# Two pre-norm layers with attention, a quantised feed-forward and routed experts: order of stacked rows, of expert weight loads, of down-projections and of second sends

**Profile.** One profiled execution on the slowest core, in us unless ns is written; L12 is line 12 of the kernel. 1 busy time (PEld: TensorE's weight loads), 2 busy tenths in 40 slices (PEclk: granted clock), 3 DMA queues, 4 the chain that ended last, 5 costly groups with the idle time before them and its releaser, 6 DMA issues. The chain is left out here.

```text
span 2067.5 us, 33167 instructions
## 1 busy us (share of the span) xinstructions
PE 1646.6 (80%) x12860; PEld 637.6 (31%) x12944; DVE 1183.7 (57%) x2068; ACT 1451.3 (70%) x2503; POOL 227.8 (11%) x255
## 2 busy tenths in 40 slices
PE   5389999999999999532788778887788788860894
PEld 3022222222222222321233233433343233220673
DVE  8699999999999991782354516352444333122112
ACT  4157877877787788202999889997999899960221
POOL 4400000000000000110000000010001033303354
PEclk9589999999999999666999989998999999985897
DMA  4200000000000000411011111111011111102333
GB/s 137 105 3 27 34 34 28 25 25 25 30 35 32 25 5 2 191 54 80 35 47 61 68 55 47 54 67 80 31 47 69 76 62 71 48 1 75 105 102 106
DMA packets 70093, 113.84 MB, mean 55 GB/s; under 512 B 7298, under 2 KB 56392, under 8 KB 64304
## 3 DMA queue, kind: packets, MB, share of 16 engines
q1 hardware_dynamic: 64688, 94.96, 13.0%
q0 software_dynamic: 5248, 16.75, 2.2%
HBM read 73.58 MB, written 37.95 MB: 54 GB/s over the span
## 5 line engine op out<-in xcount | busy, mean ns | idle before, releaser
L729 ACT ACTIVATE probs<-psS 128x512 f32<-128x512 f32 x1024 | 556.4, 596 | 188.3 <-PE psS L633 186.9
L748 DVE TENSOR_REDUCE max_of_halves<-psM 128x2 f32<-128x1024 f32 x512 | 617.7, 1222 | 47.0 <-PE psM L602 17.6
L1362 ACT ACTIVATE exps<-cpsS 128x1024 bf16<-128x1024 f32 x512 | 535.4, 1079 | 17.8 <-PE cpsS L1163 16.2
L1372 ACT ACTIVATE cprobs<-cpsS 128x1024 f32<-128x1024 f32 x256 | 275.5, 1076 | 115.6 <-PE cpsS L1150 106.2
L1163 PE MATMUL cpsS<-rotary_stack 128*128 128x512 bf16 x968 | 287.2, 387 | 86.2 <-ACT exps L1362 76.9
L653 PE MATMUL psO<-probs,plain_v 128*9 128x256 f32 x4096 | 317.3, 382 | 4.9 <-issue 2.3
L602 PE MATMUL psM<-plain_top 64*128 64x512 bf16 x1024 | 212.2, 395 | 40.2 <-DVE max_of_halves L748 22.7
L1146 PE MATMUL cpsS<-rotary_stack 128*128 128x512 bf16 (+3 forms) x740 | 190.6, 332 | 52.6 <-ACT cprobs L1372 33.6
L633 PE MATMUL psS<-plain_top 64*128 64x512 bf16 x1024 | 213.4, 388 | 7.4 <-issue 6.1
L633 PE MATMUL psS<-plain_rest 64*128 64x512 bf16 x1024 | 207.7, 378 | 0.0
L1163 PEld LDWEIGHTS cpsS<-rotary_stack 128*128 128x128 bf16 x1024 | 73.8, 99 | 271.6 <-ACT exps L1362 223.9
(11 more groups left out here) (266 smaller groups left out, 1629.1 us busy)
## 6 DMA issues: line engine op xcount, KB each, us to landing
rotary_stack<-q_parts SPq DMA_DIRECT2D x48, 192.0 KB
rotary_stack<-k_parts SPq DMA_DIRECT2D x48, 192.0 KB
rotary_stack<-q_rot_parts SPq DMA_DIRECT2D x48, 192.0 KB
rotary_stack<-k_rot_parts SPq DMA_DIRECT2D x48, 192.0 KB
plain_top<-q_parts SPq DMA_DIRECT2D x64, 96.0 KB
plain_top<-k_parts SPq DMA_DIRECT2D x64, 96.0 KB
tokens_taken<-sent_rows POOLq DMA_DIRECT2D x4, 1048.0 KB, 7.6
e_x<-tokens_taken SPq DMA_DIRECT2D x16, 262.0 KB, 4.5
```

The lines of the kernel that those rows point to most:

```text
L729: act.activation(pr[n % SLOTS_P][:, h, :], psS[u % RING][:, :], ACT.Exp, scale=SCALE).then_inc(s_e, 1)
L748: dve.tensor_reduce(mh[g % 2][:, :, hh, t, kh:kh + 1].rearrange("p e o -> p (e o)"), psM[n % 2][:, :, :], AX.X, ALU.max).then_inc(s_r, 1)
L1362: act.activation(ex[y_ % EX][:, :, :], psS[n % 3][:, :, :], ACT.Exp, scale=SCALE, accum_out=den[:, at:at + 1]).then_inc(s_e, 1)
L1372: act.activation(pr[quad % 2][:, y_, :, :], psS[n % 3][:, :, :], ACT.Exp, scale=SCALE).then_inc(s_e, 1)
```

**Timings so far.**

| what | us |
|---|---|
| runs | 2067.16, 2067.35, 2069.55 (median 2067.35) |
| profiled execution, its own time | 2069.35 |
| its span, first to last instruction | 2067.5 |
| PE busy | 1646.6 (80%) |
| ACT busy | 1451.3 (70%) |
| DVE busy | 1183.7 (57%) |
| POOL busy | 227.8 (11%) |
| stage of the experts, first issue to end | 1901.14 to 2067.5 |

**Reference program.**

```python
x = x + L0_attn(_layernorm(x))   # 16 heads of 8, softmax over 1024 keys
x = x + L0_ffn(_layernorm(x))    # rows and weights rounded to FP4 in blocks of 16; h = silu(gate) * up; 352 hidden
x = x + L1_attn(_layernorm(x))   # 16 heads: exp(rotated scores), causal, over the sum of exp(plain scores) of all keys
x = x + L1_ffn(_layernorm(x))    # 8 experts, top 2, capacity 512 rows per expert and choice

scores = jax.nn.softmax(xf @ router_w, axis=-1)
expert_weights, top_experts = jax.lax.top_k(scores, TOP_K)
for k in range(TOP_K):
    y = _dispatch_compute(xf, top_experts[:, k].astype(jnp.int32), w1, w2, capacity)
    out = out + y * expert_weights[:, k][:, None]
return out.reshape(sl, bs, hs) + bias
```

**Patch.** Four edits are made together.

- The sources of the stack loads are walked channel by channel (8), and within a channel part by part, in `Plain.top_copies` and `Rotary.copies`. The rows of q's and k's stacks are permuted alike, so each product sums the same terms. The transfers are as many and as large as before.
- A batch's 16 sends are 16 tasks of the plan, each with a cost of 3 units for batches 0 to 2. The order of PE's, DVE's and ACT's labels stays the same, but for the next point. For the last batch only the 8 first choices are sent in the late stage; POOL sends the 8 second choices at the start of the expert stage.
- Where the plan has one bank, `d` is cut in two: `d_head` does tiles 0 and 1, and `d` does tiles 2 and 3 one unit later.
- The 16 expert weight loads go into the four stacks of set 0, which group 14 read last. SP issues them in group 15, once all scores of group 14 are made, in place of the start of the expert stage.

```diff
--- before.py
+++ after.py
@@ top_copies @@
-                        todo.append((to, rows[0:js, g, e, :, :, :].rearrange("j d h n -> j d (h n)")))
+                        todo.append((to, rows[0:js, g, e, :, :, :].rearrange("j d h n -> d j (h n)")))
                     else:
-                        todo.append((to, rows[i, g, e, :, :, :].rearrange("d h n -> d (h n)").unsqueeze(0).broadcast_to(
-                            [js, DH, HG // 2 * N])))
+                        todo.append((to, rows[i, g, e, :, :, :].rearrange("d h n -> d (h n)").unsqueeze(1).broadcast_to(
+                            [DH, js, HG // 2 * N])))
@@ Rotary.copies @@
-                    todo.append((to, rows[:, g, :, :]))
+                    todo.append((to, rows[:, g, :, :].rearrange("a d n -> d a n")))
                 else:
-                    todo.append((to, rows[i, g, :, :].unsqueeze(0).broadcast_to([PARTS, DH, HG * N])))
+                    todo.append((to, rows[i, g, :, :].unsqueeze(1).broadcast_to([DH, PARTS, HG * N])))
@@ paced @@
-        now = max(now, at)
-        order.append((now, label))
+        if label[0] != "send":
+            now = max(now, at)
+        if label[0] == "d" and banks == 1:
+            order.append((now, ("d_head",) + label[1:]))
+            now += 1.0
+        order.append((begin if label[0] == "send" else now, label))
         left.remove(t)
-    return order
+    return sorted(order, key=lambda x: x[0])
@@ choice_tasks @@
-    tasks.append((("send", b), "other", 0.5, [("ps", b)], first))
+    earlier = [("ps", b)]
+    for k, i in [(k, i) for k in range(2 if b < B - 1 else 1) for i in range(TB)]:
+        tasks.append((("send", b, k, i), "other", 3.0 if b < B - 1 else 0.2, earlier, first))
+        earlier = [("send", b, k, i)]
@@ late_phase, PE @@
+            def down(n, cc, tiles, to):
+                for i in tiles:
+                    wait_kept(pe, ("h", n, cc * TC + i))
+                    for j, (at, width) in enumerate(FC):
+                        ins = pe.matmul(to[:, i * P:(i + 1) * P], ht[0:width, i, j, :], wd[0:width, j, :],
+                                        start=(j == 0), stop=(j == 2))
+                return ins
...
+                if kind == "d_head":
+                    begun.add(whole)
+                    down(n, label[2], range(TC // 2), to)
+                    return
...
+                    ins = down(n, label[2], range(TC // 2 if label in begun else 0, TC), to)
@@ late_phase, SP @@
+                    if u == 1 and g == G - 1:
+                        sp.wait_ge(s_s, g * U)
+                        experts.load(sp)
@@ expert_phase, POOL @@
+            for i in range(TB):
+                send_row(p, pool, send, slots, B - 1, 1, i, s_sent)
             for s in range(NS):
@@ expert_phase, SP @@
             sp.dma_start(bt[:, :], bias.rearrange("a b d -> (a b) d").broadcast_to([P, D])).then_inc(s_b, 16)
-            for e in range(E):
-                sp.dma_start(a[:, e, :], w1[e, :, :]).then_inc(s_we[share[e]], 16)
-                sp.dma_start(w[:, e, :, :], w2[e, :, :].rearrange("(f q) d -> q f d", q=P)).then_inc(s_we[share[e]], 16)
@@ expert_phase, PE: hidden(s) @@
-                if s < E:
-                    pe.wait_ge(s_we[share[s]], 32 * SHARES[share[s]])
+                if s == 0:
+                    pe.wait_ge(experts.s_we, experts.LOADED)
```

More of the change, by code:

```diff
@@ L1139, in _ @@
         def _(pe):
+            begun = set()
             def part_of(g, cq, j, h, out):
@@ L1198, in chunk_sum @@
                 ins.then_inc(s_av, 1)
+            def down(n, cc, tiles, to):
[5 more added lines that the diff above has]
+                return ins
             def fill(label):
                 kind, n = label[:2]
-                if kind not in SLOT_KINDS:
+                whole = ("d",) + label[1:] if kind == "d_head" else label
+                if whole[0] not in SLOT_KINDS:
                     return
-                to = bank(label)
-                if earlier[use[label]] is not None:
-                    wait_kept(pe, slot_label[earlier[use[label]]])
+                to = bank(whole)
+                if earlier[use[whole]] is not None and whole not in begun:
+                    wait_kept(pe, slot_label[earlier[use[whole]]])
+                if kind == "d_head":
+                    begun.add(whole)
+                    down(n, label[2], range(TC // 2), to)
+                    return
                 if kind in ("x", "px", "rt"):
@@ L1723, in work @@
                 elif kind == "send":
[L1724 to L1736, removed]
+                    k, i = label[2:]
+                    if k == 0 and i == 0:
+                        if n >= 2:
+                            for kk in range(2):
+                                pool.wait_ge(s_sent[kk][n % 2], 16 * TB * (n // 2))
+                        pool.iota(send[:, n % 2, :, WHO].bitcast(I32), pattern=[[P, TB]], base=n * N,
+                                  channel_multiplier=1).then_inc(s_who, 1)
+                        pool.wait_ge(s_who, n + 1)
+                        pool.wait_ge(s_slot, n + 1)
+                    send_row(p, pool, send, slots, n, k, i, s_sent)
             for _, label in plans[0]:
@@ L1796, in _, with __init__, up, down @@
                 work(label)
-def expert_phase(p, s_sent, w1, w2, bias, out):
+class ExpertWeights:
+    def __init__(self, p, c, stacks, w1, w2):
+        homes = [stacks.stacks[n][0][:, :, :].rearrange("p h n -> p (h n)").bitcast(F32) for n in range(4)]
+        self.half = E // 2
+        self.a = [x.rearrange("p (e f) -> p e f", f=F) for x in homes[0:2]]
+        self.w = [x.rearrange("p (e f d) -> p e f d", f=FE, d=D) for x in homes[2:4]]
+        self.w1, self.w2 = w1, w2
+        self.s_we = c.enter_context(p.nc.semaphore("experts_loaded"))
+        self.LOADED = 16 * 2 * E
+    def load(self, sp):
+        for e in range(E):
+            half, at = e // self.half, e % self.half
+            sp.dma_start(self.a[half][:, at, :], self.w1[e, :, :]).then_inc(self.s_we, 16)
+            sp.dma_start(self.w[half][:, at, :, :], self.w2[e, :, :].rearrange("(f q) d -> q f d", q=P)).then_inc(self.s_we, 16)
+    def up(self, e, at):
+        return self.a[e // self.half][:, e % self.half, at:at + P]
+    def down(self, e, f):
+        return self.w[e // self.half][:, e % self.half, f, :]
+def expert_phase(p, send, slots, experts, s_sent, bias, out):
     nc = p.nc
@@ L1917, in down @@
                         ins = pe.matmul(psY[s % 2][:, t * P:(t + 1) * P], ht[s % 2][:, f, t * P:(t + 1) * P],
-                                        w[:, s % E, f, :], start=(f == 0), stop=(f == FE - 1))
+                                        experts.down(s % E, f), start=(f == 0), stop=(f == FE - 1))
                 ins.then_inc(s_y, 1)
@@ L1993, in build @@
                 softmax_phase(p, plain, stacks, fw)
-            late_phase(p, fw, stacks, s_sent, (cos, sin), w_qkv1, w_out, b_out, router)
-        expert_phase(p, s_sent, w1, w2, bias, outs[0])
+            send = c0.enter_context(nc.sbuf_tensor("sent_rows", [P, 2, TB, ROW], F32))
+            slots = c0.enter_context(nc.sbuf_tensor("slots", [P, 2, T], U32))
+            experts = ExpertWeights(p, c0, stacks, w1, w2)
+            late_phase(p, fw, stacks, send, slots, experts, s_sent, (cos, sin), w_qkv1, w_out, b_out, router)
+            expert_phase(p, send, slots, experts, s_sent, bias, outs[0])
 def rotary_tables():
```

18 lines of the change are left out of this document (5 added, 13 removed).

**Outcome.** The kernel now needs 4.0% less time.

The changed kernel takes 1986.08 us in the median of 8 runs (1983.88 to 1988.55), the kernel before 2069.74 beside it. The ratio is 0.9599, 95% interval 0.9589 to 0.961. The forecast of 1981 us was a ratio of 0.9582, and the range of 1966 to 2003 holds the time. Of the 5 us between forecast and time, 2.4 are the kernel before, which the forecast took at 2067.35. The profiled execution took 1983.84 us with a span of 1982.0, which is 85.5 less than the span of before.

A forecast was written before the change was run, and what follows sets the result against it. Each stage has its own limit: PE the first attention, ACT the second except PE's waits for stack loads at 80 GB/s. 18.4 + 34.5 + 6.0 + 6.4 + 20.7 = 86.0; 2067.35 - 86.0 = 1981 us, range 1966 to 2003.

The forecast's parts named there:

- The mechanism: Stack loads: the source's outermost count sets the number of DMA engines, so 8 values bring the share near 0.5.
- the waits at groups 4, 8 and 12: PE's three later waits for stack loads in the second attention: all 34.5 us go; lower end 31.3.
- The lead: First set of stack loads before the second attention's scores: 14.6 us in place of 33.0, gain 18.4 us.
- I estimate 8/3 of the rate, 213 GB/s: Stack loads: 8 values outermost raise 80 GB/s to 213, so a set takes 11.1 + 3.5 = 14.6 us.
- rival (a): Stack loads held at their destination, 160 GB/s: lead gains 14.7, group 4 keeps a 3.2 us wait; 1988 us, chance 0.17.
- The rule of the Trainium skill's page: Four neighbouring partitions share a port of about 27.2 GB/s; 24 partitions reach 163 GB/s, set 18.0 us, lead gain 15.0.
- The first projection: Stores sharing DMA engines with the first group's loads: the last six take 11.5 us, not 17.46; gain 6.0, ends 0 and 6.7.
- The down projections: Second attention: cutting six down projections in two reduces ACT's idle time; gain 6.4 us, ends 0 and 11.2.
- A half takes 1.47 and costs 0.40: Down projections: scores made ahead cover 1.07 us of each half, so two halves cost 0.80, not 1.87.
- The sign named for it: Changed profile: ACT's idle time at each down projection below 1 us.
- The end: Start of the expert stage: earlier barrier and weight loads bring the first hidden product 20.7 us sooner; bounds 16.8 and 22.5.
- The sends: Sends of batches 0 to 2 run one behind another as before: cost 0, at most 2 us.

The follow-up runs named there:

- the ten runs: All runs with the new source walk and stack loads writing neighbouring partitions, the changed kernel among them; first sets 16.5 to 18.3 us, mean packets 0.395 to 0.403 us.
- the run with late weights: Changed kernel with the 16 expert weight loads issued at the start of the expert stage again, behind the bias's load: 1996.47 us, ratio 0.9645.
- the run with the bias behind: Changed kernel with DVE's addition of the bias moved behind its copies of the first two turned tiles in the expert stage: 1981.55 us, ratio 0.9583.

**Why the prediction was right, and where not.**

*The mechanism* was right: the DMA share rose from 0.19 to 0.50, so 8 values outermost took 8 engines as 3 had taken 3, and the waits at groups 4, 8 and 12 went with it (34.5 forecast, 34.3 measured).

*The lead* failed in its size, in the step "I estimate 8/3 of the rate, 213 GB/s": eight engines on neighbouring partitions did not give 8/3 of what three gave. The packets grew from 0.316 to 0.40 us, the set took 18.1, and 14.9 us came instead of 18.4. This is rival (a) in its price for the lead (14.7) and, in some executions, at group 4, where 0 to 5.1 us stay. The reason against (a), that the following transfers overlap on other partitions, did not hold in the lead: 210 GB/s came when it was over, and no other run with neighbouring rows came to that packet time. The rule of the Trainium skill's page "SBUF — State Buffer" (Door 1) gave an estimated 18.0 us for the set and 15.0 for the lead, against 18.1 and 14.9 here and sets of 16.5 to 18.3 in the ten runs.

*The first projection* failed in its size too: 6.0 with an upper end of 6.7, and 8.8 measured. The step counted the issue times of six stores at the earlier pace, but the stage ends with the landing of the last, which stands behind the loads as well.

*The down projections* were the worst step: 6.4, and 2.3 measured. "A half takes 1.47 and costs 0.40" gave each half a full cover. Between the halves PE gains little on ACT, since it has fills and value products to do as well. The lower end, 0, was nearer. The sign named for it, less than 1 us of ACT's idle time at each, came at one of the six (0.3); the others have 1.1 to 2.4.

*The end* was right in size and order (20.7 and 20.9): 11.0 from the weights, the rest from the sends, and DVE's addition as what is late next. *The sends* cost nothing, as said.

Not forecast: the 3.6 us of idle time behind the waits, which the range had room for, and 2.0 us ahead of the first stack load, which belong to no edit (below). Short and long steps nearly cancel: 86.0 forecast, 85.5 in the profiled executions, 83.7 by the medians. The lead and the down projections fell short by 7.6 us together, and terms too small or not forecast made up for it, so that the sums agree this closely is luck.

**What to carry to other kernels.**

A transfer that uses 3 of 16 engines shows itself by a DMA share of 0.19 in a stretch where all else is idle; give its outermost index more values. Then look where the engines write: rows spread over the partitions, at the same cost, shortened the packets by a seventh. Cutting a long fill in two pays only if PE has slack between the halves and the users of its bank move along; and at a stage's start, work that nothing waits for belongs behind the first copies.

**What the hardware showed that I had not expected.**

The same instructions ran 2 us apart where the granted clock rose at different times. Matched one by one, ACT's instructions in the run with late weights fall 0.9 us behind those of the changed kernel in the first 100 us of the softmax, and 1.5 more in the lead. Stretches in the lead's feed-forward, of the changed kernel and of that run (columns as in the earlier trace rows):

```profile
842.25:847.25 5.00, 4.26 (x17) 2.62 (x17) 0.69 (x1) 3.11 (x7) 2.22 (x5) 0.98 0.33 136
```

```profile
842.25:847.25 5.00, 4.36 (x11) 2.43 (x10) 1.40 (x3) 1.73 (x4) 1.34 (x4) 0.50 0.32 136
```

At 0.98, nearly all of it at 2.4 GHz, PE made 17 products in these 5 us, at 0.50 (1.2 GHz) eleven; PE had been busy for 4.31 and 4.09 of the 5 us before, at 0.50 in both. Differences of 2 us between kernels are therefore read from a place, not from a span.

A send of POOL takes 0.97 us, but the one that began beside DVE's addition took 4.88 us in the changed kernel, and it ended 0.8 us behind the addition. In the run with the bias behind, where the addition came 3.9 us later, the send beside it took 4.48 and ended 0.8 us behind it again. The addition itself was no longer than without sends. The Trainium skill's page "SBUF — State Buffer" (section "SBUF: two separate sides") has DVE and GpSimd share a pair of ports with an exclusive lock; these rows agree with that, and no run here tests the lock by itself.
